# Inputs stored by transfer, small inputs in one packed transfer, masking without a gap, low-rank products in fp16 passes

**Trace summary.** How to read it: one execution, slowest core, us unless ns; L and a number is a source line. 1 busy time by engine, 2 the same in 40 slices (tenths; PEclk the granted TensorE clock), 3 DMA queues, 4 the chain that set the end, 5 groups by cost and what they waited for, 6 DMA issues and landing times.

```text
span 355.1 us, 7989 instructions
## 1 busy us (share of the span) xinstructions
PE 347.4 (98%) x2738; PEld 217.4 (61%) x2739; DVE 238.5 (67%) x616; ACT 171.0 (48%) x290; POOL 147.7 (42%) x252
## 2 busy tenths in 40 slices
PE   7999999999999999999999999999999999999996
PEld 3544444455455454567458777777777777766655
DVE  1279889997765764789985555555555555655696
ACT  1176558558558548534541333333343333324493
POOL 4049485656646644000013356565555555422000
PEclk9999999999999999999999999999999999999999
DMA  7996232552443421010005344444355343212963
GB/s 205 379 389 222 59 102 78 158 160 74 143 137 101 137 78 61 1 61 0 2 1 180 111 135 164 152 159 160 123 172 181 118 160 126 64 44 51 347 227 118
DMA packets 21961, 47.42 MB, mean 134 GB/s; under 512 B 3120, under 2 KB 12080, under 8 KB 21808
## 3 DMA queue, kind: packets, MB, share of 16 engines
q1 hardware_dynamic: 17760, 37.63, 31.0%
q0 software_dynamic: 3456, 9.44, 8.4%
q10 hardware_dynamic: 720, 0.02, 0.1%
HBM read 29.25 MB, written 8.91 MB: 107 GB/s over the span
## 4 chain that ended last, share of the span: by engine, by line
PE 75%; DVE 15%; ACT 4%; issue 3%; DMA 2%; SPq 0%; DVEq 0%; ACTq 0%
PE bank L1137 54%; PE bank L1148 7%; PE bank L1309 4%; PE bank L1412 4%; DVE x L845 3%; PE bank L1387 2%; DMA x<-wc 2%; DVE prod L1026 2%; PE bank L1163 2%; DVE yg L940 1%; ACT w1s L641 1%; ACT sil L652 1%; DVE acts L1034 1%; PE bank L1225 1%; ACT acts L666 1%
## 5 line engine op out<-in xcount | busy, mean ns | idle before, releaser
L1137 PE MATMUL bank<-w0s,hs 128*128 128x512 f16 x384 | 86.5, 379 | 0.2 <-DVE x L845 0.2
L508 POOL TENSOR_TENSOR w1s<-piece,w1s 128x170 f16<-128x170 f32 x128 | 60.5, 512 | 43.8 <-ACT piece L601 43.8
L845 DVE SCALAR_TENSOR_TENSOR x<-bank,coef,x 128x256 f32<-128x256 f32 x128 | 54.7, 477 | 16.9 <-PE bank L1137 16.6
L517 POOL DMA_INDIRECT rows<-token_store,row_in x36 | 35.1, 974 | 74.5 <-DVE row_in L971 45.3
L1137 PEld LDWEIGHTS bank<-w0s,hs 128*128 128x128 f16 x384 | 37.1, 98 | 42.6 <-DVE x L845 0.6
L1137 PE MATMUL bank<-hs,w1s 128*128 128x512 f16 x264 | 59.4, 379 | 0.3 <-DVE prod L1026 0.2
L1137 PE MATMUL bank<-w1s,rT 128*128 x336 | 54.5, 313 | 0.0
L523 POOL DMA_INDIRECT results<-yb,row_out x36 | 35.8, 994 | 39.5 <-ACT yb L690 37.4
L1137 PEld LDWEIGHTS bank<-hs,w1s 128*128 128x128 f16 x264 | 25.2, 98 | 29.2 <-DVE prod L1026 1.3
L684 ACT ACTIVATE ract<-prod 128x352 f16<-128x352 f32 x36 | 17.9, 497 | 51.8 <-DVE prod L1109 31.9
L1137 PEld LDWEIGHTS bank<-w1s,rT 128*128 128x128 f16 x336 | 31.7, 98 | 14.6
(11 more groups left out here) (178 smaller groups left out, 494.8 us busy)
## 6 DMA issues: line engine op xcount, KB each, us to landing
piece<-w SPq DMA_DIRECT2D x16, 680.0 KB, 3.9
xrow<-w1s SPq DMA_DIRECT2D x8, 704.0 KB
xrow<-w1s SPq DMA_DIRECT2D x8, 384.0 KB
w1s<-results SPq DMA_DIRECT2D x6, 512.0 KB, 10.0
x<-wc SPq DMA_DIRECT2D x4, 512.0 KB, 7.1
w1s<-xT SPq DMA_DIRECT2D x4, 512.0 KB, 11.2
w1s<-w SPq DMA_DIRECT2D x4, 512.0 KB, 10.6
token_store<-xrow SPq DMA_DIRECT2D x4, 512.0 KB, 2.9
```

Source lines behind the costliest of these rows:

```text
L508: ins = nc.gpsimd.tensor_tensor(w1s[:, LO, at], piece[:, i % 2, part], w1s[:, HI, at], ALU.subtract)
L517: pool.indirect_dma_start(rows[:, i % 2], None, token_store, bass.IndirectOffsetOnAxis(row_in[:, slot_tile(i):slot_tile(i) + 1], 0)).then_ ...
L845: nc.vector.scalar_tensor_tensor(x1[:, t], bank[(n + a) % 4][:, h * D:(h + 1) * D], coef[:, t, e:e + 1], x1[:, t], ALU.mult, ALU.add).then ...
L1137: mm = nc.tensor.matmul(out_ap, l, r, start=(i == 0), stop=(i == len(terms) - 1))
```

**Timings so far.**

| | us |
|---|---|
| median of 3 runs | 356.31 |
| the profiled execution's own time | 356.88 |
| its span, first to last instruction | 355.1 |
| TensorE busy (98% of the span) | 347.4 |
| VectorE busy (67%) | 238.5 |
| ScalarE busy (48%) | 171.0 |
| GpSimd busy (42%) | 147.7 |

**Computes.**

```python
def L0_cond(x, y, weight, mask, bias):          # y = cond_8, 4 batches x 8
    masked_w = weight * mask[None, :, :]
    w_bot = jnp.einsum('bg,got->bot', y, masked_w)
    return jnp.einsum('bnt,bot->bno', x, w_bot) + bias

def L0_ffn(x, router_w, expert_weights):        # top 2 of 8 experts, softmax shares
    probs = jax.nn.softmax(x @ router_w.T, axis=-1)
    topk_vals, topk_idx = jax.lax.top_k(probs, 2)
    topk_w = topk_vals / (topk_vals.sum(-1, keepdims=True) + 1e-06)
    ...                                         # sum of (x @ expert + prob) * share

def L1_cond(x, w, W_base, b_base, As, Bs):      # w = cond_8, rank 16 for each of 8
    out = jnp.einsum('btc,oc->bto', x, W_base) + b_base
    h = jnp.einsum('btc,erc->bter', x, As)
    return out + jnp.einsum('bter,eor,be->bto', h, Bs, w) * 2.0

def L1_ffn(x, ...):                             # 2 shared and top 2 of 8 routed SwiGLU experts, F = 352
    ...

x = x + L0_ffn(L0_cond(x, cond_8, ...), ...)    # x is (4, 512, 256) float32
x = x + L1_ffn(L1_cond(x, cond_8, ...), ...)
```

**Change tried.** The inputs are stored in memory so that what one transfer reads is one block: the conditioning weights by group and half, the inputs by batch, layer 0's expert weights by pair, layer 1's weights by piece. The five small inputs and the mixing coefficients come in one tensor of 48 columns, the first transfer of SyncE's queue. The scalings of the biases and the split of the router stand ahead of the masking, so that the four masked multiplications follow one another. `lora` takes fp16 operands in three passes: ScalarE makes the high parts and scales the base weights, VectorE the low parts. `take_logits` of the last two batches moves ahead of the ranking in step 0, and ScalarE copies two row tiles ahead of the biases in steps 3 and 5, instead of all four behind them.

```diff
-        rin = sb("rin", [P, 2, KT, E], F32)
-        ycol = sb("ycol", [P, GH * B], F32)
+        tiny = sb("tiny", [P, small.shape[1]], F32)
+        ends = [0, GH * B, GH * B + 2 * KT, GH * B + 2 * KT + 2 * KT * E, small.shape[1]]
+        ycol, b_in, rin, ercol = (tiny[:, a:b] for a, b in zip(ends, ends[1:]))
+        b_in = b_in.rearrange("p (l k) -> p l k", l=2)
+        rin = rin.rearrange("p (l k e) -> p l k e", l=2, k=KT)
         stack = sb("stack", [P, Q], F32)
         mix = sb("mix", [P, GH * B, Q], F32)
-        ercol = sb("ercol", [P, B], F32)
-        b_in = sb("b_in", [P, 2, KT], F32)
...
-        lbw = sb("lbw", [P, 2, D], F32, second)
+        las = sb("las", [P, 2, D], F16, second)
+        lbw = sb("lbw", [P, 2, 2, D], F16, second)
...
         def _(sp):
-            sp.dma_start(ycol[:], cond_gt).then_inc(sm["s_y"], 16)
+            sp.dma_start(tiny[:], small).then_inc(sm["s_small"], 16)
             for k in range(KT):
                 for h in range(GH):
-                    sp.dma_start(wc_in[:, h, k], wc[:, h, k]).then_inc(s_wc[h * KT + k], 16)
+                    sp.dma_start(wc_in[:, h, k], wc[h, k]).then_inc(s_wc[h * KT + k], 16)
             sp.dma_start(mask_in[:], mask).then_inc(sm["s_mask"], 16)
 
             def load_x(c):
-                sp.dma_start(x_in[c], xT[:, :, c * S:(c + 1) * S]).then_inc(s_xin[c], 16)
+                sp.dma_start(x_in[c], xT[c]).then_inc(s_xin[c], 16)
 
             def load_w0(j):
-                sp.dma_start(w0_in[j], w0[:, :, j * PW:(j + 1) * PW]).then_inc(s_w0in[j], 16)
+                sp.dma_start(w0_in[j], w0[j]).then_inc(s_w0in[j], 16)
 
             load_x(0)
...
             load_w0(1)
             sp.wait_ge(sm["s_mixed"], B)
-            sp.dma_start(x1[:, 0:TPB], x[:, 0:TPB]).then_inc(s_x1[0], 16)
+            sp.dma_start(x1[:, 0:TPB], x[0]).then_inc(s_x1[0], 16)
             load_w0(2)
             load_w0(3)
-            sp.dma_start(x1[:, TPB:NT], x[:, TPB:NT]).then_inc(s_x1[1], 16)
+            for c in range(1, B):
+                sp.dma_start(x1[:, c * TPB:(c + 1) * TPB], x[c]).then_inc(s_x1[1], 16)
 
             sp.wait_ge(sm["s_h"], B * KT)
...
                     sp.wait_ge(sm["s_pclo"], i - 1)
-                sp.dma_start(piece[:, i % 2], w1_flat[:, i * PIECE:(i + 1) * PIECE]).then_inc(s_piece[i], 16)
+                sp.dma_start(piece[:, i % 2], w1[i]).then_inc(s_piece[i], 16)
...
@@ -552,14 +557,8 @@
 
             act.wait_ge(sm["s_pool"], 2)
             nc.scalar.activation(exp_warm[:], ident[0:1, 0:1], ACT.Exp)
-            act.wait_ge(s_wc[0], 16)
-            act.dma_start(b_in[:, 0], bias0).then_inc(sm["s_small"], 16)
-            act.dma_start(b_in[:, 1], bias1).then_inc(sm["s_small"], 16)
-            act.dma_start(rin[:, 0], router).then_inc(sm["s_small"], 16)
-            act.dma_start(rin[:, 1], gate).then_inc(sm["s_small"], 16)
-            act.dma_start(ercol[:], cond_er).then_inc(sm["s_small"], 16)
-            act.wait_ge(sm["s_small"], SMALL)
-            nc.scalar.activation(rs[:, :, :, HI], rin[:], ACT.Copy, scale=SW).then_inc(sm["s_rsp"], 1)
+            act.wait_ge(sm["s_small"], 16)
+            nc.scalar.activation(rs[:, :, :, HI], rin, ACT.Copy, scale=SW).then_inc(sm["s_rsp"], 1)
 
...
@@ -599,6 +598,19 @@
                                      scale=SW).then_inc(sm["s_pchi"], 1)
                 act.wait_ge(sm["s_pchi"], i + 1)
                 nc.scalar.activation(piece[:, i % 2], piece[:, i % 2], ACT.Copy, scale=SW).then_inc(sm["s_pcsc"], 1)
+
+            def lora_hi(b):
+                if b >= 2:
+                    act.wait_ge(sm["s_lora"], b - 1)
+                nc.scalar.activation(lbw[:, b % 2, HI], lb[:], ACT.Copy,
+                                     scale=er_sc[:, b:b + 1]).then_inc(sm["s_lbhi"], 1)
+
+            act.wait_ge(sm["s_lw"], 48)
+            nc.scalar.activation(las[:, HI], la[:], ACT.Copy, scale=SW).then_inc(sm["s_lahi"], 1)
+            act.wait_ge(sm["s_ersc"], 1)
+            lora_hi(0)
+            lora_hi(1)
+            nc.scalar.activation(wb_in[:], wb_in[:], ACT.Copy, scale=SWC).then_inc(sm["s_wbsc"], 1)
 
             def wl_hi(b):
                 act.wait_ge(sm["s_wlf"], b + 1)
@@ -620,14 +632,19 @@
                     add_bias(0)
                     add_bias(1)
                 if m == 1:
-                    act.wait_ge(s_x1[1], 16)
+                    act.wait_ge(s_x1[1], 16 * (B - 1))
                     act.wait_ge(sm["s_r0"], 2)
-                if m == 3:
-                    act.wait_ge(sm["s_r0"], 3)
+                if m in (3, 5):
+                    copy_rows((m - 3) // 2, (0, 1))
                 if m + 1 < TWO:
+                    if m == 3:
+                        act.wait_ge(sm["s_r0"], 3)
                     add_bias(2 * m + 2)
                     add_bias(2 * m + 3)
-                if m >= 3 and m % 2 == 1:
+                if m in (3, 5):
+                    copy_rows((m - 3) // 2, (2, 3))
+                    lora_hi((m + 1) // 2)
+                if m == TWO - 1:
                     copy_rows((m - 3) // 2)
                 split_piece(2 * m + 1)
 
@@ -727,22 +744,20 @@
 
             dve.wait_ge(sm["s_pool"], 2)
             link(nc.vector.tensor_reduce(stack[:], ident[:].rearrange("p (q m) -> p m q", m=Q), AX.X, ALU.add))
-            dve.wait_ge(sm["s_y"], 16)
+            dve.wait_ge(sm["s_small"], 16)
             nc.vector.tensor_tensor(mix[:], stack[:].unsqueeze(1).to_broadcast([P, GH * B, Q]),
-                                    ycol[:].unsqueeze(2).to_broadcast([P, GH * B, Q]),
+                                    ycol.unsqueeze(2).to_broadcast([P, GH * B, Q]),
                                     ALU.mult).then_inc(sm["s_mix"], 1)
-            dve.wait_ge(sm["s_mask"], 16)
-            masked(0)
-            dve.wait_ge(sm["s_small"], SMALL)
             nc.vector.tensor_scalar(b_sc[:, 0], b_in[:, 0], SH0, None, ALU.mult)
             nc.vector.tensor_scalar(b_sc[:, 1], b_in[:, 1], SH1, None, ALU.mult).then_inc(sm["s_bsc"], 1)
-            masked(1)
+            nc.vector.tensor_scalar(er_sc[:], ercol, LORA_SCALE * SWC, None, ALU.mult).then_inc(sm["s_ersc"], 1)
             dve.wait_ge(sm["s_rsp"], 1)
             parts = rs[:].rearrange("p l k a e -> p (l k) a e")
-            nc.vector.scalar_tensor_tensor(parts[:, :, LO], rin[:].rearrange("p l k e -> p (l k) e"), SW,
+            nc.vector.scalar_tensor_tensor(parts[:, :, LO], rin.rearrange("p l k e -> p (l k) e"), SW,
                                            parts[:, :, HI], ALU.mult, ALU.subtract).then_inc(sm["s_rsp"], 1)
-            masked(2)
-            masked(3)
+            dve.wait_ge(sm["s_mask"], 16)
+            for b in range(B):
+                masked(b)
             h_lo(0, 0)
 
             def each(a, tiles):
@@ -812,13 +827,16 @@
             def lora_scaled(b):
                 if b >= 2:
                     dve.wait_ge(sm["s_lora"], b - 1)
-                nc.vector.tensor_scalar(lbw[:, b % 2], lb[:], ercol[:, b:b + 1], LORA_SCALE * SWC, ALU.mult,
-                                        ALU.mult).then_inc(sm["s_lbw"], 1)
+                dve.wait_ge(sm["s_lbhi"], b + 1)
+                nc.vector.scalar_tensor_tensor(lbw[:, b % 2, LO], lb[:], er_sc[:, b:b + 1], lbw[:, b % 2, HI],
+                                               ALU.mult, ALU.subtract).then_inc(sm["s_lbw"], 1)
 
             def wl_sum(b):
 
                 dve.wait_ge(sm["s_lora"], b + 1)
-                nc.vector.scalar_tensor_tensor(wl[:, b % 2], wb_in[:], SWC, lora_bank(b)[:], ALU.mult,
+                if b == 0:
+                    dve.wait_ge(sm["s_wbsc"], 1)
+                nc.vector.scalar_tensor_tensor(wl[:, b % 2], lora_bank(b)[:], 1.0 / SW, wb_in[:], ALU.mult,
                                                ALU.add).then_inc(sm["s_wlf"], 1)
 
             def wl_lo(b):
@@ -848,11 +866,11 @@
                     if m == 0 and j == 0:
                         h_lo(0, 3)
                     if m == 0 and j == 2:
-                        dve.wait_ge(sm["s_lw"], 48)
+                        dve.wait_ge(sm["s_lahi"], 1)
+                        nc.vector.scalar_tensor_tensor(las[:, LO], la[:], SW, las[:, HI], ALU.mult,
+                                                       ALU.subtract).then_inc(sm["s_lalo"], 1)
                         lora_scaled(0)
                         lora_scaled(1)
-                    if m == 1 and j == 0:
-                        take_logits(0, 2, PARTS[2])
                     if m in (1, 3) and j == 2 - m // 2:
                         shares0((m + 1) // 2, PARTS[(m + 1) // 2])
                     if j == 0 and m >= 3 and m % 2 == 1:
@@ -867,6 +885,7 @@
                     lora_scaled((m + 1) // 2)
                 if m == 0:
                     take_logits(0, 1, PARTS[1])
+                    take_logits(0, 2, PARTS[2])
                 if m in (0, 2):
                     largest(PARTS[m // 2 + 1])
```

(65 more changed lines are left out.)

**Effect.** About level: a run takes 0.40% less time than it did.

The changed kernel takes 354.84 us, the median of 7 runs (354.39 to 355.78), against 356.31 us (356.02 to 356.91). The ratio is 0.9960 (95% interval 0.9951 to 0.9969), so it is faster by 0.4%, 1.47 us by the medians. The profiled execution took 354.84 us, with a span of 353.1 us.

A forecast was written before the change was run, and what follows sets the result against it. The prediction took TensorE, busy 347.4 of 355.1 us, as the bound. It summed 356.3 - 0.5 (opening) - 0.85 (low-rank products) - 0.4 (row copies) + 0.65 (VectorE's added work) = 355.2 us, 8 in 10 between 353.8 and 356.6.

The forecast's parts named there:

- faster as the likeliest side: Whole kernel: chance 0.50 for faster by over 0.3%, 0.39 for within 0.3%, 0.11 for slower by over 0.3%.
- The opening: Start of TensorE's work: waits of 0.58 and 0.32 us for conditioning weights shrink through block layout; 0.5 us counted.
- The cap that the prediction set: Opening: the first weight slice cannot be used before warm-up matmuls end at 5.59 us, so at most 0.9 us.
- The packed small transfer and the unsplit masking: Opening: they start other work earlier, but TensorE does not wait for it there; no gain counted.
- The low-rank products: Four batches' matmuls on TensorE: fp16 takes about 0.65 us instead of 0.86 each, saving 0.85 us in all.
- VectorE's added work: First step, between third and fourth pair: split of A and two combined operations add 0.4 to 1.0 us, 0.65 counted.
- The copies of token rows: TensorE's 0.4 us wait for ScalarE's copies should go, as two tiles are copied ahead of the bias.
- The strongest way to the other side: First weights no earlier, and VectorE's and ScalarE's added work at 37 to 78 us outweighs TensorE's saving: 357.0 us.
- Its other condition: Opening, part of the way to 357.0 us: the block layout brings the first weights no earlier.

**Why the prediction was right in its sum and wrong in two of its terms.**

The prediction was 355.2 us (353.8 to 356.6) with faster as the likeliest side, and 354.84 us was measured. The sum came out because errors of opposite sign nearly cancel: the fp16 products cost time where a net gain of 0.20 us was forecast, and a move that the sum left out brought more than that. So much of the hit is luck.

**Main cause.** Most of the gain, 1.00 of 1.39 us in the traces, comes from the order of work on ScalarE and VectorE in layer 0's expert stage, and the rest from the opening. The kernel with both reorderings and fp32 products had a stage of 102.12 us, against 103.25 before and 102.25 with all of the change. Both are needed: the split of ScalarE's row copies alone shortened the stage by 0.30 us. With ScalarE's row copies put back behind the biases, the changed kernel took 355.42 us, and 0.60 us more from step 3 to the end of the stage. With VectorE's fetch of the last logits put back behind the first pair of step 1, it took 355.30 us, with a stage 0.48 to 0.76 us longer (beside two kernels that have the fetch ahead). The fp16 form takes 0.13 to 0.39 us back.

**The opening, 0.5 us expected.** The prediction took away both waits for the weights and let the mixing start at the filler's end. 0.39 us showed, but the mixing started no earlier, at 6.27 us instead of 6.16, and only the wait for the second slice, 0.32 us, was won there. The first weights landed near 4.5 us instead of 6.05, ahead of the filler's end. The filler of 14 matmuls, which had bridged the wait, now held it back to 6.27 us. With the filler taken away the mixing began at 4.91 us and the kernel took 353.93 us. The cap that the prediction set, the filler's end at 5.59, was read from the trace before, in which the filler took 0.95 us. In the two other traces with the old layout it took 0.94 and 1.18; in all five with the block layout it ran at half rate and took 1.70. That the earlier weights come from the block layout was shown with that layout alone: the first slice landed 3.5 us after its issue instead of 4.8. The packed small transfer and the unsplit masking were said not to touch TensorE; no run takes them alone, and the mixing starts at 6.27 us with and without them. One page of the Trainium skill, "DMA: Bandwidth & Descriptors", under "Latency and other measured facts", tells of copies slowed by large powers of two between the rows in memory, and advises laying tiles out contiguously. It starts from a pitch of 512 KiB. Here rows of 4 KiB lay 16 KiB apart and the rate between 3 and 6 us was 221 GB/s, against 337 with the block layout alone: the advice holds here, and why the old layout was slower is not shown.

**The low-rank products, 0.85 us expected.** This is the step that failed. TensorE's saving was sized well, 0.21 us for each product, but it was counted for all four. The first two lie ahead of points where TensorE waits for VectorE, and what it saved it gave back there. VectorE's added work was sized well (0.65 us expected; 0.7 between the changed kernel and the same kernel with fp32 products). The two together were forecast to save 0.20 us. Beside the same kernel with fp32 products, the fp16 form was 0.51 us behind after these waits, in step 1, and 0.77 without the filler; the last two products won back 0.17 and 0.21, so that it cost 0.13 or 0.39 us. In the kernel before, the fp16 form alone lengthened the stage by 0.34 us (356.54 us against 356.32 beside it, no difference by the interval).

**The copies of token rows, 0.4 us expected.** The mechanism was right and the size half of what the waits cost. The list of waits of the matmuls gives the 0.38 us ahead of the transposes. It leaves out a second wait inside their group, which took 0.88 us instead of 0.61; the weight load of its second half waited 0.26 us for ScalarE's next copy. In the trace the lead grew by 0.80 us across them, from 0.39 to 1.19. What reached the end was 0.60 us with the rest of the change. With this part added alone to the kernel before, 0.30 us was left, since VectorE was then the next to be late.

**The fetch of the logits, not in the sum.** The prediction passed over this move. It takes TensorE's transposes of step 1 off VectorE's path: with the move undone they waited 1.11 us for it. Without it the changed kernel took 0.46 us more by the medians. No run has this move alone, so what it is worth without the split of the row copies is open.

**The strongest way to the other side** was that VectorE's and ScalarE's added work costs more than TensorE saves. For the fp16 part this is what happened, but not for the sum, as the two reorderings outweigh it. Its other condition, that the block layout brings the first weights no earlier, did not come true.

What stays open: the kernel with fp32 products was 0.7 us faster than the changed one by the medians, and the stages account for 0.13 to 0.39 us. The remainder may lie in the opening, which differs between executions, or in the noise of the medians; no run separates them. The opening's 0.39 us rest on three traces of the new opening, while a fourth (fp32 products) began the projection at 13.68 us and had gained 0.05. Nor is it shown what stretches VectorE's small operations: one of them in step 1 took 0.18 us in the changed kernel and 0.58 in two kernels with the same instructions up to there, and TensorE was 0.26 us later behind it. The block layouts of the inputs and of the expert weights were not run alone.

**What to carry to other kernels.**

Where an engine is busy 98% of the time and another runs level with it, a saving on the first is only worth what the second does not take back: follow it to the next wait, and count there. Cheap reorderings of what the busy engine waits for can be worth more than its own shorter instructions. A wait inside a group of matmuls can be missing from the list of their waits: look at the group's length, and at the waits of the weight loads (PEld). A stage read from one execution has a noise of its own, here 0.3 us; compare it first between kernels that do the same work in it. When a transfer is made faster, what was put there to bridge it (fillers, warm-up) has to shrink with it.

**What the runs showed of the hardware.**

TensorE's rate doubled at a different moment of each opening: near 4.8 us in the kernel before, near 5.4 without the filler, near 6.3 in the changed kernel, and near 7.2 with the weights' layout alone. It had been issuing matmuls from 1.25 us on in all of them. The granted clock stood at 1.00 throughout, so the spacing of equal matmuls was the only sign. The 8 long warm-up matmuls took 3.54 us before and 3.59 after, which is the 1.2 GHz level (their 4096 columns would take 3.41 us at 1.2 GHz and 1.71 at 2.4). The 14 short ones took 0.94, 0.95, 1.18 or 1.70 us; in the traces with 0.95 and 1.70 they start 0.056 and 0.107 us apart. The Trainium skill, "TensorE: Matmul & The Clock Gate", under "Wait — 56ns, not 53.3ns?", gives 106.7 ns from start to start for 128 columns in the slow state and 55.6 ns in the fast one, and the traces agree. The five traces with a doubling after 6 us all have the weights early and the filler; the two with early weights and no filler doubled before 5.6 us. Whether the one brings the other was not tried.
